# First cross-attention of a two-layer decoder: the shifted queries are made by VectorE instead of ScalarE and GpSimd

## The chip, the cores and the metric

The kernel runs on one core of a Trainium2 chip. The metric is the device time of one execution in microseconds (us). A core has five engines that run their own instruction streams and meet at semaphores: TensorE (PE in the profile; its weight loads are PEld), VectorE (DVE), ScalarE (ACT), GpSimd (POOL) and SyncE (SP), which issues most of the DMAs.

## The reference, cut to what matters

The input `x` has 16 batches of 128 rows and 256 columns. It passes six blocks with residual additions: attention, cross-attention, a mixture of 32 experts, a recurrent block, a second cross-attention, a mixture of 8 experts. The change lies in the second of them:

```python
    x = x + _L0_attn_ref(_layernorm(x, axis=-1), ...)
    x = x + _L0_xattn_ref(_layernorm(x, axis=-1), ctx_2048, ctx_2048)
    x = x + _L0_ffn_ref(_layernorm(x, axis=-1), ...)
    ...
    def _L0_xattn_ref(q, k, v):        # 8 heads of 16 rows, 256 queries and 256 keys per batch
        qh = q.reshape(b * h, d // h, m)
        kh = k.reshape(b * h, d // h, -1)
        vh = v.reshape(b * h, c // h, -1)
        scale = 1.0 / jnp.sqrt(jnp.asarray(d // h, dtype=q.dtype))
        qk = jnp.einsum('bdm,bdn->bmn', qh, kh) * scale
        sm = jax.nn.softmax(qk, axis=-1)
        ret = jnp.einsum('bmn,bcn->bcm', sm, vh)
        return ret.reshape(b, c, m)
```

## The kernel before

One batch is one 128 x 256 tile `x_sb[:, b, :]`. Its rows are the channels of the 8 heads, 16 rows each, and its columns are the queries. A head's product needs the 16 rows of that head alone, so the kernel works with 32-row groups `j` (0 to 3) and a parity `par`: group `j` with parity 0 is head 2j, with parity 1 head 2j + 1. In `c_qm[:, b % 2, par, :]` the rows of the other parity are zero. In `c_k` one of these idle rows is one instead. That row is used to subtract each query's largest score inside the second product.

The stage is a software pipeline of steps t, written out by hand on every engine; each engine works through its own list in order and waits on semaphores. Step t of TensorE (`cross0_tensor`, from L792) is, in this order:

- `scores(t, 0)` (matmuls of L809): scores of batch t, parity 0, queries in rows, for j = 0 to 3, in two halves, each j into a bank of its own;
- from t = 13 on, every fourth step, `rank_rows0` (L1345 to L1350), which belongs to the routing of the expert block that follows;
- `scores_T(t, 0)` (L832): the scores again, of batch t - 2, turned (keys in rows) and with the maximum already subtracted, from `c_k` and `c_q1`. Banks are handed round a ring of six (`ring0`). So group j = 2 may start only when the row maximum of batch t, parity 0, group 0 has been taken out of its bank, and j = 3 only after that of group 1. These are the waits on `max_ready` in L823 to L831;
- `weigh` (L785): the products of the exponentials `c_e` with the values and with ones, for batch t - 3, and after it `turn_rows0` (L1325);
- `scores(t, 1)`, more `weigh`, `route_logits0` (L1333), `scores_T(t, 1)`, `weigh`;
- `maxima(t)` (L845): two transposes that turn the row maxima of batch t into bank 3.

VectorE (`cross0_vector`, L954) takes the eight row maxima of batch t (L963, `row_max(t, par, j)`), and between them `attend` (L951: the weighted sum of batch t - 4 by the inverse), the moments of that batch (L437, L440, L442), and from t = 10 on pieces of the routing of the expert block (`route0_at`).

ScalarE (`cross0_scalar`, L915) starts a step with the logarithm of the sums (L909), then copies the turned maxima from bank 3 twice into `c_mx` (L924), each time multiplied by the column `one_row[:, par]`, which is one in a single row of each 32, then finishes the inverse (L913), and later takes the eight exponentials (L902).

GpSimd (`cross0_gpsimd`, L1035) waits for the two copies, then computes `c_q1 = c_qm - c_mx` for both parities at once (L1042), then adds the residual (`residual`, L1008), prepares the queries of batch t + 1 (`cross0_prepare`: L1022, L1025, L1031), pads the values of batch t - 2 (L1000), takes the reciprocal deviation (L448) and the scaled row for the experts (L1070). From t = 14 on it also sends rows to the expert buffers, four indirect DMAs for each batch (`send_slots`, L1530).

Of the kernel before, what the change touches and what calls it, by code (L numbers as in the profile page):

```python
# [15 lines left out]
ALU = mybir.AluOpType  # L16
ACT = mybir.ActivationFunctionType
AX = mybir.AxisListType

NB, T, D = 16, 128, 256  # L20
# [12 lines left out]
HX = 8  # L33
# [67 lines left out]
def await_count(eng, sem, count):  # L101

    if isinstance(count, int) and count <= 0:
        return
    eng.wait_ge(sem, count)  # L105
# [38 lines left out]
def decoder_kernel(nc, A, out):  # L144
    with ExitStack() as ctx:  # L145
        def keep(name, shape, dt=F32):
            return ctx.enter_context(nc.sbuf_tensor(name, shape, dt))
# [14 lines left out]
        def table(name, rows=128):  # L162
            at, width = CONST_AT[name]
            return const[0:rows, at:at + width]
# [19 lines left out]
        c_rm = keep("c_rm", [128, 2, 2])  # L184
        c_nm = keep("c_nm", [128, 2, 2])
        c_max = keep("c_max", [128, 2, 2, 2, 128])
        c_mx = keep("c_mx", [128, 2 * D])
        c_vT_in = keep("c_vT_in", [128, 2, 2, T])
        c_vT = keep("c_vT", [128, 2, 2, HX, 32])
        c_e = keep("c_e", [128, 2, 2, 4, 2 * D])  # L190
# [8 lines left out]

        cross = {k: [sem(f"c_{k}{i}") for i in range(m)] for k, m in (("ctx_in", 2), ("vT_in", 2))}  # L200
        cross |= {k: sem(f"c_{k}") for k in (
            "k_tiles", "qm_ready", "s_in_psum", "max_ready", "mT_in_psum", "mx_ready", "q1_ready",
            "sT_in_psum", "e_ready", "vT_ready", "pv_done", "inv_ready", "att_ready", "h_ready", "sqc_ready",
            "sq_ready", "ss_in_psum", "ss_ready", "inv_norm", "unit_ready")}
        pool_chain = Count(sem("pool_done"))
# [557 lines left out]
        def ring0(t, slot):  # L763

            return RING0[(16 * t + slot) % 6]
# [26 lines left out]
        def cross0_tensor(pe, done):  # L792
# [23 lines left out]

            def scores_T(t, par):
                b = t - 2
                if par == 0:
                    pe.wait_ge(S["q1_ready"], b + 1)  # L820
                for half in range(2):
                    for j in range(4):
                        if half == 0:  # L823
                            if par == 0 and j < 2:
                                await_count(pe, S["e_ready"], HX * (b - 1) + 7 + j)
                            elif par == 0:
                                await_count(pe, S["max_ready"], min(HX * t + 1 + j - 2, HX * NB))
                            elif j < 2:
                                await_count(pe, S["e_ready"], HX * b + 3 + j)
                            else:  # L830
                                await_count(pe, S["max_ready"], min(HX * t + 5 + j - 2, HX * NB))  # L831
                        mm = nc.tensor.matmul(  # L832
                            bank[:, ring0(t, 4 + 8 * par + j), half * D:half * D + D],
                            head_rows(c_k[:, b % 4, par, half * 128:half * 128 + 128], j),
                            head_rows(c_q1[:, b % 2, par, :], j), start=True, stop=True,
                            tile_position=(32 * j, 0))
                        if half == 1:
                            mm.then_inc(S["sT_in_psum"], 1)

            def maxima(t):  # L840
                pe.wait_ge(S["max_ready"], HX * t + HX)
                await_count(pe, S["mx_ready"], 2 * t)
                await_count(pe, m_s_ready, t - 5)
                for mh in range(2):
                    mm = nc.tensor.transpose(bank[:, 3, mh * 128:mh * 128 + 128], c_max[:, t % 2, 0, mh, :], ident)  # L845
                mm.then_inc(S["mT_in_psum"], 1)
# [68 lines left out]
        def cross0_scalar(act):  # L915
            S = cross
            for t in range(NB + 10):
                if 4 <= t < NB + 4:
                    inverse_log(act, t - 4, 0)
                if 1 <= t <= NB:  # L920
                    act.wait_ge(S["mT_in_psum"], t)
                    await_count(act, S["q1_ready"], t - 1)
                    for par in range(2):
                        nc.scalar.activation(c_mx[:, par * D:par * D + D], bank[:, 3, 0:D], ACT.Copy,  # L924
                                             scale=table("one_row")[:, par:par + 1]).then_inc(S["mx_ready"], 1)
                if 4 <= t < NB + 4:
                    inverse(act)
                if t == 2:
                    act.wait_ge(slots_zero, 16 * 9)
                if 2 <= t < NB + 2:  # L930
                    exps(act, t - 2, t - 2, [ring0(t, 4 + j) for j in range(4)], 0, DX ** -0.5)
                if t == NB + 3:
                    nc.scalar.preload_act_table(ACT.Sigmoid)
                    first_of_last(act)
                if 6 <= t < NB + 6:
                    keep_hT0(act, t - 6)
                if t in (NB + 3, NB + 4):
                    sigmoid0(act, t - NB - 3)
                if 6 <= t < NB + 6:
                    keep_scores(act, t - 6)  # L940
                if t >= NB + 5:
                    sigmoid0(act, t - NB - 3)
                if 2 <= t < NB + 2:
                    exps(act, t - 2, t - 2, [ring0(t, 12 + j) for j in range(4)], 1, DX ** -0.5)
            sigmoid0(act, 7)

        def attend(dve, b, c, pv, done):
# [6 lines left out]
        def cross0_vector(dve, done):  # L954
            S, count = cross, dve_chain

            def row_max(t, par, j):
                dve.wait_ge(S["s_in_psum"], HX * t + 4 * par + j + 1)
                if par == 0 and j == 0:
                    dve.wait_ge(pad_ready, 3)  # L960
                    await_count(dve, S["mT_in_psum"], t - 1)
                at = parity_rows(par, j)
                nc.vector.tensor_reduce(  # L963
                    c_max[:, t % 2, 0, :, at:at + 1],
                    bank[:, ring0(t, 8 * par + j), :].rearrange("p (a m) -> p a m", a=2),
                    AX.X, ALU.max).then_inc(S["max_ready"], 1)

            count.did(nc.vector.memset(r_seen[:, :], 0.0))
            for t in range(NB + 10):
                b = t - 4 if t < NB + 4 else -1  # L970
                for par in range(2):
                    for j in range(4):
                        if t < NB:
                            row_max(t, par, j)
                        if b >= 0 and par == 0 and j == 1:
                            attend(dve, b, b, 0, done)
                        if b >= 0 and par == 1 and j < 3:
                            if j == 0:
                                dve.wait_ge(x_ready, done + b + 1)
                            else:  # L980
                                count.sync(dve)
                            stats_part(dve, count, b, j)
                    route0_at(dve, t, par)
                    if t in HIDDEN0[par]:
                        hidden0(dve, HIDDEN0[par][t])
                if t in (NB + 6, NB + 8):
                    add0(dve, t - NB - 6)
                    add0(dve, t - NB - 5)
            hidden0(dve, 7)
            for q in range(4, 8):  # L990
                add0(dve, q)
# [25 lines left out]
        def cross0_prepare(pool, b):  # L1017
# [8 lines left out]
                                              ALU.mult, ALU.mult))  # L1026
            count.sync(pool)
            await_count(pool, S["s_in_psum"], HX * (b - 1))
            await_count(pool, S["q1_ready"], b - 1)
            for par in range(2):  # L1030
                nc.gpsimd.tensor_scalar(  # L1031
                    c_qm[:, b % 2, par, :], x_sb[:, b, :], c_rm[:, b % 2, par:par + 1],
# [2 lines left out]
        def cross0_gpsimd(pool, rdone):  # L1035
            S = cross
            for t in range(NB + 5):
                if 1 <= t <= NB:
                    pool.wait_ge(S["mx_ready"], 2 * t)
                    pool.wait_ge(S["qm_ready"], 2 * t)  # L1040
                    await_count(pool, S["sT_in_psum"], HX * (t - 2))
                    nc.gpsimd.tensor_tensor(  # L1042
                        c_q1[:, (t - 1) % 2].rearrange("p o m -> p (o m)"),
                        c_qm[:, (t - 1) % 2].rearrange("p o m -> p (o m)"), c_mx[:, :],
                        ALU.subtract).then_inc(S["q1_ready"], 1)
                if 4 <= t < NB + 4:
                    residual(pool, t - 4, t - 4)
                if 2 <= t + 1 < NB:
# [269 lines left out]

        def turn_rows0(pe, t, r):
            pe.wait_ge(m_h_ready, r + 1)  # L1320
            pe.wait_ge(cross["mx_ready"], 2 * min(t, NB))
            await_count(pe, m_s_ready, r)
            await_count(pe, r_taken, (t - RG - 5) // RG)
            for i in range(KT):
                mm = nc.tensor.transpose(bank[:, 3, i * T:(i + 1) * T], rows[:, r, i * 128:(i + 1) * 128], ident)  # L1325
            mm.then_inc(m_hT_in_psum, 1)
# [13 lines left out]

        def rank_rows0(pe, t, g):
            pe.wait_ge(m_hot_ready, g + 1)
            pe.wait_ge(cross["mx_ready"], 2 * min(t, NB))
            pe.wait_ge(m_s_ready, min(t - 6, NB))
            nc.tensor.matmul(m_ranks, table("before"), r_chosen[:, :, :], start=True, stop=False)  # L1345
            for b in range(RG - 1):
# [1077 lines left out]
```

## Time and profile before

| | us |
|---|---|
| median of 3 runs | 918.96 (918.38 to 922.68) |
| the profiled execution: its own time | 916.96 |
| the profiled execution: span of the core | 915.1 |
| TensorE busy | 774.9 (85%) |
| VectorE busy | 587.6 (64%) |
| ScalarE busy | 375.1 (41%) |
| GpSimd busy | 392.1 (43%) |
| first cross-attention, from the first L809 to about the last L832 | 206.8 to 391 of the span |

The span runs from the first to the last instruction of the core; the time of a run is a little longer. Busy shares are averages over six blocks with different limits, so the stage has to be read by itself: through the waits inside it and through a timeline of one step. In a timeline row the first number is the start, the second the time from there to the end of the last of the merged instructions, and a bracket gives the idle time of the engine before the row and what ended it.

### The profile page before, as it was taken

Reading aid. Unit: us, or ns where it says so; the run is one execution under the profiler, and the core shown is the slowest. Engines: PE = TensorE matmul, PEld = TensorE weight load, DVE = VectorE, ACT = ScalarE, POOL = GpSimd, SP = SyncE. Lnnn points to the kernel's source line nnn. Section 1 sums busy time; section 2 is a strip of 40 time slices with the busy share of each in tenths; the row PEclk is TensorE's granted clock in tenths of the full one; section 3 lists DMA queues with packets and bytes.
Section 4 is the critical chain, followed back from the end, with each engine's and each line's share of the span. In section 5 each row is a group of like instructions: output and inputs, shape, how many; then the busy total and the mean of one; then the engine's idle time right before and its main releaser. Section 6 shows DMA issues by size and latency. Waiting matters only on the chain. (4 is left out here: it accounts for less than half of the span.)

```text
span 915.1 us, 21765 instructions
## 1 busy us (share of the span) xinstructions
PE 774.9 (85%) x7619; PEld 486.5 (53%) x7619; DVE 587.6 (64%) x1812; ACT 375.1 (41%) x991; POOL 392.1 (43%) x540
## 2 busy tenths in 40 slices
PE   1899999888999999988829939888999999889980
PEld 0566666654555555545526526554455555458860
DVE  5878888836555677666617757886555575565554
ACT  1344444321545555630004323443577876214430
POOL 4100001104355556887635544553344465634550
PEclk9989999999999999999969968999799999789995
DMA  4991000002763011500019957320111111124437
GB/s 159 416 407 22 3 2 3 2 2 66 249 228 107 24 27 32 175 10 6 3 32 251 289 176 229 93 65 0 35 37 36 30 55 43 70 81 131 146 113 275
DMA packets 71498, 94.48 MB, mean 103 GB/s; under 512 B 12183, under 2 KB 62513, under 8 KB 70240
## 3 DMA queue, kind: packets, MB, share of 16 engines
q1 hardware_dynamic: 63376, 82.10, 27.5%
q0 software_dynamic: 8016, 11.00, 3.7%
q8 instruction: 63, 1.03, 0.5%
q14 instruction: 43, 0.35, 0.1%
HBM read 50.03 MB, written 52.77 MB: 112 GB/s over the span
## 5 line engine op out<-in xcount | busy, mean ns | idle before, releaser
L902 ACT ACTIVATE c_e<-bank 128x512 f32<-128x512 f32 x256 | 132.1, 602 | 76.1 <-PE bank L832 54.1
L448 POOL TENSOR_TENSOR rstd<-moments,minus_half 128x1 f32<-128x1 f32 x80 | 47.9, 599 | 190.6 <-DVE moments L442 190.2
L963 DVE TENSOR_REDUCE c_max<-bank 128x2 f32<-128x512 f32 x128 | 83.0, 682 | 60.3 <-PE bank L809 60.2
L1530 POOL DMA_INDIRECT xp_dram<-both,m_slot x64 | 63.6, 993 | 22.2 <-issue 18.5
L785 PE MATMUL bank<-c_e,c_vT 128*32 128x256 f32 x1024 | 68.5, 385 | 4.3 <-DVE c_att L951 4.2
L785 PE MATMUL bank<-c_e,const 128*32 128x256 f32 x1024 | 67.4, 380 | 0.0
L832 PE MATMUL bank<-c_q,c_k 32*128 32x256 f32 x512 | 57.2, 405 | 4.9 <-DVE c_max L963 4.8
L2207 POOL DMA_INDIRECT back_dram<-c_e,t_to x39 | 37.9, 973 | 41.5 <-DVE t_to L2161 29.7
L593 ACT ACTIVATE a_pT<-bank 76x512 f32<-76x512 f32 x64 | 32.7, 591 | 48.1 <-PE bank L520 48.1
L1042 POOL TENSOR_TENSOR c_q<-c_qm,c_mx 128x512 f32<-128x512 f32 x16 | 20.3, 1267 | 68.3 <-ACT c_mx L924 68.3
L785 PEld LDWEIGHTS bank<-c_e,c_vT 128*32 128x32 f32 x1024 | 27.1, 109 | 40.7 <-issue 29.1
L832 PEld LDWEIGHTS bank<-c_q,c_k 32*128 32x128 f32 x512 | 34.8, 183 | 20.0 <-DVE c_max L963 15.5
L1637 POOL DMA_INDIRECT back_dram<-c_e,d_to x32 | 29.1, 910 | 37.7 <-DVE d_to L1624 21.9
L785 PEld LDWEIGHTS bank<-c_e,const 128*32 128x32 f32 x1024 | 32.0, 110 | 23.7 <-issue 4.8
L951 DVE TENSOR_TENSOR c_att<-bank,c_inv 128x256 f32<-128x256 f32 x32 | 13.5, 420 | 44.9 <-ACT c_inv L913 44.9
L1008 POOL TENSOR_TENSOR x_sb<-c_att,x_sb 128x256 f32<-128x256 f32 x32 | 23.8, 744 | 42.9 <-DVE c_att L951 42.9
L809 PE MATMUL bank<-c_k,c_qm 32*128 32x256 f32 x512 | 38.5, 401 | 3.7 <-DVE c_max L963 2.1
L437 DVE BATCH_NORM_STATS2 bn<-x_sb 128x6 f32<-128x256 f32 x80 | 33.6, 420 | 11.5 <-POOL x_sb L1008 8.2
L2117 PE MATMUL bank<-wgu,m_hT 128*128 x156 | 40.4, 381 | 0.3 <-ACT m_hT L2140 0.3
L778 PE MATMUL bank<-const 128*128 128x512 f32 x74 | 40.3, 651 | 0.0
L2196 POOL DMA_INDIRECT xp_dram<-both,l_slot x32 | 32.0, 999 | 14.3 <-issue 7.5
L1131 PE MATMUL bank<-c_k 32*128 32x256 f32 x512 | 38.0, 407 | 0.0
(295 smaller groups left out, 1827.3 us busy)
## 6 DMA issues: line engine op xcount, KB each, us to landing
xp_dram<-c_e SPq DMA_DIRECT2D x8, 2048.0 KB, 23.0
both<-back_dram SPq DMA_DIRECT2D x24, 512.0 KB, 5.0
back_dram<-both SPq DMA_DIRECT2D x16, 512.0 KB, 4.3
wgu<-in_W_gu SPq DMA_DIRECT2D x32, 256.0 KB, 4.1
d_x<-xp_dram SPq DMA_DIRECT2D x39, 128.5 KB, 2.0
c_vT_in<-in_contextT SPq DMA_DIRECT2D x32, 128.0 KB, 2.2
wdn<-in_W_down SPq DMA_DIRECT2D x32, 128.0 KB, 4.4
xp_dram<-both SPq DMA_DIRECT2D x5, 536.0 KB, 4.6
```

The costliest lines, as they stand in the source:

```text
L437: count.did(nc.vector.bn_stats(bn6[:, way, :], x_sb[:, b, :]))
L448: nc.gpsimd.tensor_tensor(rstd[:, bass.ds(b, 1)], moments[:, b, 1:2], minus_half[:, 0:1], ALU.pow).then_inc(ready or rstd_ready, 1)
L778: nc.tensor.matmul(bank[:, free, :], ident, const[:, 0:512], start=True, stop=True)
L785: mm = nc.tensor.matmul(bank[32 * j:32 * j + 32, pv, den * D:den * D + D], w, c_e[:, b % 2, par, j, half * D:half * D + D], start=(par == ...
L809: mm = nc.tensor.matmul(bank[:, ring0(t, 8 * par + j), mh * D:mh * D + D], head_rows(c_qm[:, t % 2, par, mh * 128:mh * 128 + 128], j), hea ...
L832: mm = nc.tensor.matmul(bank[:, ring0(t, 4 + 8 * par + j), half * D:half * D + D], head_rows(c_k[:, b % 4, par, half * 128:half * 128 + 12 ...
L902: nc.scalar.activation(c_e[:, b % 2, par, j, :], bank[:, banks[j], :], ACT.Exp, scale=scale).then_inc(cross["e_ready"], 1)
L963: nc.vector.tensor_reduce(c_max[:, t % 2, 0, :, at:at + 1], bank[:, ring0(t, 8 * par + j), :].rearrange("p (a m) -> p a m", a=2), AX.X, AL ...
L1131: mm = nc.tensor.matmul(bank[:, ring1(t, 5 * par + j), half * D:half * D + D], head_rows(c_kn[:, b % 2, half * 128:half * 128 + 128], j), ...
L1530: pool.indirect_dma_start(out=xp_dram, out_offset=bass.IndirectOffsetOnAxis(ap=m_slot[:, b, k:k + 1], axis=0), in_=rows[:, b, :], in_offse ...
L2117: mm = nc.tensor.matmul(bank[:, 6 + (c - 1) % 2, 0:2 * I1], t_xT[:, (c - 1) % 2, t, :], wgu[:, bass.ds(expert[n - 1], 1), t, :], start=(t ...
L2207: pool.indirect_dma_start(out=back1_dram, out_offset=bass.IndirectOffsetOnAxis(ap=t_to[:, n % YBUF:n % YBUF + 1], axis=0), in_=t_y[:, n % ...
```

## The change

The two masked copies on ScalarE (L924) and the subtraction on GpSimd (L1042) go away, and with them the tile `c_mx` and the semaphore `mx_ready`. VectorE makes the shifted queries instead: `shift_queries(t - 1)` in step t, right behind the first row maximum of that step. It is two scalar_tensor_tensor operations, one for each parity, which read the turned maxima straight from bank 3: turned maxima times `one_row[:, par]`, minus `c_qm`. The sign of `c_q1` is thereby turned, and the exponential takes the scale with the opposite sign. `q1_ready` counts two for a batch now.

```diff
@@ cross0_tensor
             def scores_T(t, par):
                 b = t - 2
-                if par == 0:
-                    pe.wait_ge(S["q1_ready"], b + 1)
+                pe.wait_ge(S["q1_ready"], 2 * b + 1 + par)
@@
             def maxima(t):
                 pe.wait_ge(S["max_ready"], HX * t + HX)
-                await_count(pe, S["mx_ready"], 2 * t)
+                await_count(pe, S["q1_ready"], 2 * t)
@@ cross0_scalar
-                if 1 <= t <= NB:
-                    act.wait_ge(S["mT_in_psum"], t)
-                    await_count(act, S["q1_ready"], t - 1)
-                    for par in range(2):
-                        nc.scalar.activation(c_mx[:, par * D:par * D + D], bank[:, 3, 0:D], ACT.Copy,
-                                             scale=table("one_row")[:, par:par + 1]).then_inc(S["mx_ready"], 1)
...
-                    exps(act, t - 2, t - 2, [ring0(t, 4 + j) for j in range(4)], 0, DX ** -0.5)
+                    exps(act, t - 2, t - 2, [ring0(t, 4 + j) for j in range(4)], 0, -DX ** -0.5)
@@ cross0_vector
+            def shift_queries(b):
+                dve.wait_ge(S["mT_in_psum"], b + 1)
+                dve.wait_ge(S["qm_ready"], 2 * b + 2)
+                await_count(dve, S["sT_in_psum"], HX * (b - 1))
+                for par in range(2):
+                    nc.vector.scalar_tensor_tensor(
+                        c_q1[:, b % 2, par, :], bank[:, 3, 0:D], table("one_row")[:, par:par + 1],
+                        c_qm[:, b % 2, par, :], ALU.mult, ALU.subtract).then_inc(S["q1_ready"], 1)
@@
                         if t < NB:
                             row_max(t, par, j)
+                        if 1 <= t <= NB and par == 0 and j == 0:
+                            shift_queries(t - 1)
                         if b >= 0 and par == 0 and j == 1:
                             attend(dve, b, b, 0, done)
@@ cross0_prepare
-            await_count(pool, S["q1_ready"], b - 1)
+            await_count(pool, S["q1_ready"], 2 * (b - 1))
@@ cross0_gpsimd
-                if 1 <= t <= NB:
-                    pool.wait_ge(S["mx_ready"], 2 * t)
-                    pool.wait_ge(S["qm_ready"], 2 * t)
-                    await_count(pool, S["sT_in_psum"], HX * (t - 2))
-                    nc.gpsimd.tensor_tensor(
-                        c_q1[:, (t - 1) % 2].rearrange("p o m -> p (o m)"),
-                        c_qm[:, (t - 1) % 2].rearrange("p o m -> p (o m)"), c_mx[:, :],
-                        ALU.subtract).then_inc(S["q1_ready"], 1)
@@ turn_rows0, rank_rows0
-            pe.wait_ge(cross["mx_ready"], 2 * min(t, NB))
+            pe.wait_ge(cross["q1_ready"], 2 * min(t, NB))
```

VectorE in one step of the steady part, before (the names are the tiles; `x3` means three in a row):

```order
L442 TENSOR_TENSOR moments<-mean_var,zero_eps 128x2
L963 TENSOR_REDUCE c_max<-bank 128x2 x3
L951 TENSOR_TENSOR c_att<-bank,c_inv 128x256
L963 TENSOR_REDUCE c_max<-bank 128x2 x3
L437 BN_STATS bn<-x_sb 128x6
```

Of the first three reductions one still belongs to the step before. The same place in the changed kernel:

```order
L441 TENSOR_TENSOR moments<-mean_var,zero_eps 128x2
L955 TENSOR_REDUCE c_max<-bank 128x2 x2
L965 SCALAR_TENSOR_TENSOR c_q<-bank,const,c_qm 128x256 x2
L955 TENSOR_REDUCE c_max<-bank 128x2
L943 TENSOR_TENSOR c_att<-bank,c_inv 128x256
L955 TENSOR_REDUCE c_max<-bank 128x2 x3
L436 BN_STATS bn<-x_sb 128x6
```

The two new operations stand between the first and the second row maximum of the step; the second maximum, `attend` and everything behind are two operations later in the list.

GpSimd in one step, before:

```order
L1070 TENSOR_SCALAR both<-x_sb,moments,rstd 128x256
L1042 TENSOR_TENSOR c_q<-c_qm,c_mx 128x512
L1008 TENSOR_TENSOR x_sb<-c_att,x_sb 128x256
L1022 TENSOR_TENSOR c_rm<-rstd,const 128x2
L1025 TENSOR_SCALAR c_nm<-c_rm,moments 128x2
```

And in the changed kernel:

```order
L1065 TENSOR_SCALAR both<-x_sb,moments,rstd 128x256
L1011 TENSOR_TENSOR x_sb<-c_att,x_sb 128x256
L1025 TENSOR_TENSOR c_rm<-rstd,const 128x2
L1028 TENSOR_SCALAR c_nm<-c_rm,moments 128x2
L1034 TENSOR_SCALAR c_qm<-x_sb,c_rm,c_nm 128x256 x2
```

The subtraction is gone and the residual is first in the step. TensorE and SyncE issue the same instructions in the same order as before.

## Rows read from the trace of the kernel before

**Rows 1.** The page: the span, and TensorE's granted clock in 40 slices.
```profile
span 915.1 us, 21765 instructions
PEclk9989999999999999999969968999799999789995
```

**Rows 2.** Busy time by stretch: the stage, then one step (engines, PEclk, DMA share, GB/s).
```profile
206.80:395.00 188.20, 176.63 (x2131) 102.96 (x2134) 117.89 (x305) 94.73 (x214) 103.14 (x162) 1.00 0.34 111
286.50:297.55 11.05, 10.70 (x138) 6.41 (x137) 5.76 (x12) 6.07 (x15) 5.74 (x10) 1.00 0.10 25
```

**Rows 3.** TensorE's waits in the stage: us in total, times, longest.
```profile
PE bank L832 <- DVE c_max L963: 4.8, 14, 0.4
```

**Rows 4.** Timeline of the start of step t = 9: start, us, engine, line, operation, [idle].
```profile
297.55 1.15 PE L809 MATMUL bank<-c_k,c_qm 32*128 32x256 f32 x16
...
298.58 1.26 POOL L1042 TENSOR_TENSOR c_q<-c_qm,c_mx 128x512 f32<-128x512 f32 x1 [4.45 <-ACT c_mx L924]
298.71 1.29 DVE L963 TENSOR_REDUCE c_max<-bank 128x2 f32<-128x512 f32 x2 [3.18 <-PE bank L809]
...
299.46 1.72 PE L832 MATMUL bank<-c_q,c_k 32*128 32x256 f32 x12 [0.35 <-DVE c_max L963]
299.92 0.41 DVE L951 TENSOR_TENSOR c_att<-bank,c_inv 128x256 f32<-128x256 f32 x1
300.05 0.72 PEld L832 LDWEIGHTS bank<-c_q,c_k 32*128 32x128 f32 x10 [0.30 <-DVE c_max L963]
300.25 1.28 DVE L963 TENSOR_REDUCE c_max<-bank 128x2 f32<-128x512 f32 x2
```

**Rows 5.** The scalar_tensor_tensor of the self-attention: ns shortest/median/longest.
```profile
L653 DVE SCALAR_TENSOR_TENSOR a_q<-bank,const,a_qm x32: 473/478/486, 37.2 to 188.7; 128x256 f32<-128x256 f32 x32
```

**Rows 6.** Timeline of VectorE around the first two of them.
```profile
37.22 0.87 DVE L653 SCALAR_TENSOR_TENSOR a_q<-bank,const,a_qm 128x256 f32<-128x256 f32 x2
38.01 0.78 DVE L663 TENSOR_REDUCE a_top<-bank 128x8 f32<-128x608 f32 x1
```

**Rows 7.** Timeline at the end of step t = 1.
```profile
221.18 0.44 PE L845 MATMUL bank<-const,c_max 128*128 128x128 f32 x2 [0.27 <-DVE c_max L963]
```

**Rows 8.** Timeline at step t = 2 (GpSimd, SyncE) and at the start of t = 5.
```profile
225.61 0.53 POOL L1000 COPY c_vT<-c_vT_in 128x128 f32<-128x128 f32 x2
226.17 0.39 SPq L1089 DMA_DIRECT2D c_vT_in<-in_contextT  x1
...
253.69 1.15 PE L809 MATMUL bank<-c_k,c_qm 32*128 32x256 f32 x16 [1.53 <-DMA c_k<-in_context]
```

**Rows 9.** Timeline at the start of step t = 13.
```profile
343.82 0.49 PE L1345 MATMUL bank<-r_chosen,const 128*128 128x128 f32 x2
343.91 1.29 DVE L963 TENSOR_REDUCE c_max<-bank 128x2 f32<-128x512 f32 x2 [0.82 <-PE bank L809]
```

**Rows 10.** Timeline at the start of step t = 16.
```profile
377.14 0.84 ACT L924 ACTIVATE c_mx<-bank,const 128x256 f32<-128x256 f32 x2
...
378.07 1.28 POOL L1042 TENSOR_TENSOR c_q<-c_qm,c_mx 128x512 f32<-128x512 f32 x1 [1.03 <-ACT c_mx L924]
...
378.38 0.42 DVE L951 TENSOR_TENSOR c_att<-bank,c_inv 128x256 f32<-128x256 f32 x1 [1.91 <-ACT c_inv L913]
...
379.29 1.19 POOL L1008 TENSOR_TENSOR x_sb<-c_att,x_sb 128x256 f32<-128x256 f32 x1
```

**Rows 11.** Timeline of the tail of the stage, t = 19 to 21.
```profile
399.96 3.60 PE L1359 MATMUL bank<-h_all,m_wgu 128*128 128x512 f32 x8
...
405.57 0.43 DVE L437 BATCH_NORM_STATS2 bn<-x_sb 128x6 f32<-128x256 f32 x1 [3.34 <-POOL x_sb L1008]
...
411.33 5.16 PE L1359 MATMUL bank<-h_all,m_wgu 128*128 128x512 f32 x8 [2.41 <-DVE c_e L1415]
```

**Rows 12.** Busy time by stretch, columns as in rows 2: around two waits of TensorE.
```profile
250.00:254.00 4.00, 2.47 (x38) 1.30 (x37) 0.08 (x1) 3.10 (x8) 0.88 (x1) 1.00 0.25 59
411.40:416.40 5.00, 5.00 (x9) 2.24 (x10) 3.36 (x9) 0.00 (x0) 3.78 (x5) 0.71 0.04 7
```

More of the change, by code:

```diff
@@ L186, in decoder_kernel @@
         c_max = keep("c_max", [128, 2, 2, 2, 128])
-        c_mx = keep("c_mx", [128, 2 * D])
         c_vT_in = keep("c_vT_in", [128, 2, 2, T])
@@ L201, in decoder_kernel @@
         cross |= {k: sem(f"c_{k}") for k in (
-            "k_tiles", "qm_ready", "s_in_psum", "max_ready", "mT_in_psum", "mx_ready", "q1_ready",
+            "k_tiles", "qm_ready", "s_in_psum", "max_ready", "mT_in_psum", "q1_ready",
             "sT_in_psum", "e_ready", "vT_ready", "pv_done", "inv_ready", "att_ready", "h_ready", "sqc_ready",
@@ L943, in cross0_scalar @@
                 if 2 <= t < NB + 2:
-                    exps(act, t - 2, t - 2, [ring0(t, 12 + j) for j in range(4)], 1, DX ** -0.5)
+                    exps(act, t - 2, t - 2, [ring0(t, 12 + j) for j in range(4)], 1, -DX ** -0.5)
             sigmoid0(act, 7)
@@ L1342, in rank_rows0 @@
             pe.wait_ge(m_hot_ready, g + 1)
-            pe.wait_ge(cross["mx_ready"], 2 * min(t, NB))
+            pe.wait_ge(cross["q1_ready"], 2 * min(t, NB))
             pe.wait_ge(m_s_ready, min(t - 6, NB))
```

## The prediction

> **What bounds the kernel now.** I read the page first: the span is 915.1 us, and TensorE's clock is mostly at its full level [rows 1]. Shares of the whole span say nothing on one stage, so next the busy time by stretch. In the first cross-attention TensorE is busy 176.6 of 188.2 us, and in a steady step 10.70 of 11.05 us, against 5.76 for VectorE, 6.07 for ScalarE and 5.74 for GpSimd [rows 2]. The stage runs at the pace of TensorE, and anything that makes TensorE wait in a step lengthens the stage. All that is missing in the step is 0.35 us. The list of TensorE's waits names it: 14 waits of the turned scores (L832) for VectorE's row maxima (L963), 4.8 us in all, 0.4 at most [rows 3].
>
> The timeline of one step shows where that wait stands [rows 4]. `scores(t, 0)` starts at 297.55. VectorE, idle for 3.18 us, begins the first two maxima at 298.71, and both are done at 300.00; the start of one is 1.29 - 0.68 = 0.61 behind the other (an L963 alone takes 0.68). TensorE's `scores_T(t, 0)` has done j = 0 and 1, resumes at 299.46 with j = 2 (the first maximum is out of its bank), and loads the weights of j = 3 at 300.05, just behind the end of the second maximum. So the second maximum of a step ends the last wait of TensorE. The reader should keep this: VectorE has 5 us of idle time a step, but not between these two maxima.
>
> GpSimd's subtraction, in contrast, waited 4.45 us for its input and ends at 299.84 [rows 4], while TensorE wants its result one step later. The path that the change shortens has over 8 us of slack.
>
> **The two new operations.** The self-attention has the same operation in the same shape and from the same kinds of memory: 478 ns, 473 to 486 [rows 5]. Two of them start at 37.22 and the next VectorE operation at 38.01, so two cost 0.79 us in the queue [rows 6]. All that they wait for is done earlier: the transposes precede `scores(t, 0)` on TensorE's own list, `c_qm` and the old reader of `c_q1` are a step old. They run at once behind the first maximum and push the second by 0.79. Bounds: not under 0.61 for both, the start-to-start time of one maximum, which reads as many elements (512) from the banks as the two together, and not over 2 x 0.478 = 0.96, the two end to end. A gain is excluded, since they stand in the queue ahead of the awaited maximum. I take 0.79, since the row is the same operation.
>
> The Trainium skill, "VectorE: DVE Perf Modes", section "The DRAIN you can't avoid", says that the next VectorE operation doesn't start until the pipeline of the one before is empty. By that rule the pair would cost the full 0.96, and the sum below would be 14 x 0.17 = 2.4 us more. Rows 6 speak against it here, 0.79 measured, and I go by them.
>
> **Ordinary steps.** VectorE makes a shift in steps t = 1 to 16. In t = 2 to 12, 14 and 15 TensorE waits for the second maximum as in rows 4, so each is 0.79 longer. In t = 1 there is no turned product yet, but there VectorE's chain of eight maxima ends the step (TensorE waits 0.27 for the last of them at 221.18, behind padding matmuls) [rows 7], so 0.79 again. 14 steps x 0.79 = 11.06 us. Nothing else in the step can absorb it: the exponentials, `attend`, the residual and the later maxima all follow TensorE or this queue and move by the same 0.79.
>
> **Step 13.** `rank_rows0` stands between `scores(t, 0)` and `scores_T(t, 0)` and waits for bank 3 to be read. Before, ScalarE had read it long ago, and the matmuls began at 343.82, in VectorE's shadow: no wait for maxima in this step. Now they wait for both new operations: first maximum at 343.91, + 0.61 + 0.79 + the last 0.09 (0.478 - 0.395) + 0.06 for the semaphore = 345.46 [rows 9]. That is 1.64 us later, and the second maximum is done before TensorE asks for it. + 1.64.
>
> **Step 5.** TensorE waited 1.53 us for the keys at 253.69 [rows 8]. This load is tied to SyncE's queue, which was released at 226.17 by GpSimd's copy in step 2; that copy comes at most 0.79 (step 1) + 0.36 later (in the numbers of rows 4: the new operations end at 300.20, the subtraction ended at 299.84), so the keys land at most 1.15 later. TensorE arrives 4 x 0.79 = 3.16 later, that is 1.63 behind 253.69. The whole wait is absorbed: - 1.53. If the DMAs should slip with TensorE, nothing is.
>
> **Step 16 and the tail.** Here ScalarE's copies stood ahead of the inverse, and GpSimd's subtraction (378.07) ahead of the residual (379.29) [rows 10]. Now the pair starts at about 377.15 and ends at 378.03, `attend` starts at 377.95 (before 378.38), and the residual at about 378.45: 0.84 earlier. From there on GpSimd works without a pause on indirect DMAs, and VectorE waits 3.34 us for its residual at 405.57, which TensorE then waits for at 411.33 [rows 11]. - 0.84. Ends: 0 (another chain takes over) and 1.28 + 1.03 = 2.31 (subtraction and its wait both vanish). ScalarE's 16 x 0.84 us and the other 15 subtractions are hidden before and give nothing: TensorE's list of waits has none on either of them in this stage.
>
> **Sum.** 11.06 + 1.64 - 1.53 - 0.84 = + 10.3 us. The profiled execution took 916.96 (span 915.1 and 1.9 around it), so 927.3; the median of the runs is 2.0 above that execution, so I forecast 918.96 + 10.3 = 929.3. With the terms at their ends: low 14 x 0.61 + 1.46 - 1.53 - 2.31 = + 6.2, high 14 x 0.96 + 1.81 - 0 - 0 = + 15.3 (the step 13 term moves with the pair).
>
> **Rivals.**
> - *The clock falls.* TensorE's gap in the step grows from 0.35 to 1.14 us. At 411.33, after a gap of 2.41, eight matmuls took 5.16 us where eight took 3.60 at full clock, with a mean granted clock of 0.71 [rows 11, 12]: 1.56 us for a fall to the 1.2 GHz level. If every step fell, 13 x 1.56 = 20 us more: about 949. Against it: around the 1.53 us gap in step 5 the clock stayed at 1.00 with TensorE busy 2.47 of 4.00 us [rows 12]. The Trainium skill, "TensorE: Matmul & The Clock Gate", section "A second HAM failure mode: psum-queue depth-cycling", describes such short idle times between groups of matmuls that make the clock oscillate. That is the same mechanism, and rows 12 bear it out only for the long gap. Chance 0.07.
> - *Only half of the delay arrives.* The modelled ends of matmuls could hide slack in TensorE's queue, so that of each pair only one operation counts: about + 5, 924. For it: PEld shows short "issue" pauses that I don't account for. Against it: the resumptions at 299.46 and 300.05 follow the maxima within 0.1 us. Chance 0.12.
> - *VectorE becomes the bound in the routing steps.* From t = 10 on its idle time before the maxima is down to 0.82 at t = 13 [rows 9]. If the routing pieces push later maxima too, six steps cost up to 0.79 more: + 4.7, 934. Against it: TensorE is late by as much as VectorE. Chance 0.08.
> - *Not slower.* TensorE's wait is not on the path that ends the stage, because GpSimd is: 16 subtractions of 1.26 us leave it, and the tail from t = 16 to the last indirect DMA is its own queue. Then only the tail's gain shows, 0.84 to 2.31: 916.7 to 918.1. It decides if GpSimd is behind TensorE before t = 16. Against it: GpSimd idles 4.45 us in a steady step [rows 4] and still 1.03 at t = 16 [rows 10]. Chance 0.05.
>
> The forecast itself has 0.68, with a range of its own of 926 to 932.5.
>
> **Range and chances.** A change under 0.5% (4.6 us, 914.4 to 923.6) can't be told from none here. The range of 923 to 935 takes in the half delay and the busy VectorE; it leaves out the clock and the tail's gain. Slower by over 0.5%: 0.68 + 0.07 + 0.08 and half of the 0.12, 0.89. Within 0.5%: the other half of 0.12 and a part of 0.05, less the part of the former that lies just above the bound, 0.08. Faster: 0.03.
>
> **What would show it.** In the trace after: a steady step of 11.84 us instead of 11.05; TensorE's wait for the second maximum at j = 3 about 1.1 us (0.30 before); the new pair with 0.79 to the next start, directly behind the first maximum; the step 13 rank matmuls waiting for the pair; no wait for keys in step 5; the residual of step 16 directly behind `attend`; granted clock 1.00 in the stage. From the stage's end on, everything equal but later. The prediction is wrong if the step stays at 11.05, if the pair costs much under 0.79, or if the stage grows by 10 us and a later stage gives it back.

## The result, and the profile after

The changed kernel takes 942.33 us (median of 4 runs, 939.22 to 945.36). The kernel before, in runs beside it, takes 918.83 (918.38 to 922.68). The ratio is 1.0255, with a 95% interval of 1.0220 to 1.0291: slower by 23.5 us, where 10.3 were forecast and a range up to 935 given. The profiled execution took 939.22 us with a span of 937.4.

The page of the changed kernel, its span and TensorE's granted clock in 40 slices; the line that answers to it is in [rows 1]:

```profile
span 937.4 us, 21751 instructions
PEclk9989999989899898899997996999799999899995
```

The stage lies in slices 10 to 17. Before, each of these read 9; now four of the eight read 8. TensorE's clock falls inside the stage, again and again.

TensorE's waits in the stage (us in all, times, longest), to be read against [rows 3]:

```profile
PE bank L830 <- DVE c_max L955: 13.5, 26, 0.7
PE bank L1340 <- issue: 1.6, 1, 1.6
```

The turned scores now wait twice a step in 13 steps, 0.35 for the first maximum and 0.69 for the second (13 x 1.04 = 13.5), where 14 waits made 4.8 before. The rank matmuls of step 13, which waited for nothing, wait 1.6.

The new operations (ns shortest/median/longest), as in [rows 5]:

```profile
L965 DVE SCALAR_TENSOR_TENSOR c_q<-bank,const,c_qm x32: 474/476/484, 219.2 to 406.5; 128x256 f32<-128x256 f32 x32
```

The timeline of one step (t = 8) of the changed kernel; it answers to [rows 4]. It begins at `scores(t, 0)`; the last two rows are `scores(t, 1)` and the product behind it:

```profile
300.10 1.15 PE L808 MATMUL bank<-c_k,c_qm 32*128 32x256 f32 x16
...
301.26 0.69 DVE L955 TENSOR_REDUCE c_max<-bank 128x2 f32<-128x512 f32 x1 [3.18 <-PE bank L808]
301.87 0.87 DVE L965 SCALAR_TENSOR_TENSOR c_q<-bank,const,c_qm 128x256 f32<-128x256 f32 x2
...
302.01 0.69 PE L830 MATMUL bank<-c_q,c_k 32*128 32x256 f32 x2 [0.35 <-DVE c_max L955]
302.65 0.68 DVE L955 TENSOR_REDUCE c_max<-bank 128x2 f32<-128x512 f32 x1
...
303.39 0.72 PEld L830 LDWEIGHTS bank<-c_q,c_k 32*128 32x128 f32 x10 [1.09 <-DVE c_max L955]
303.39 1.13 PE L830 MATMUL bank<-c_q,c_k 32*128 32x256 f32 x10 [0.69 <-DVE c_max L955]
...
304.44 1.67 PE L784 MATMUL bank<-c_e,c_vT 128*32 128x256 f32 x16
...
306.66 1.87 PE L808 MATMUL bank<-c_k,c_qm 32*128 32x256 f32 x16
```

Down to 303.39 this is the forecast: the pair starts at 301.87, the second maximum 0.78 behind it, and the weights of j = 3 are loaded right behind that maximum after a gap of 1.09 (0.30 before). The last two rows are not the forecast. The same 16 matmuls took 1.07 and 1.15 us before ([rows 4] has the 1.15, the line below the 1.07); here they take 1.67 and 1.87, because the granted clock is at its lower level (1.2 GHz) for part of the time.

```profile
301.11 1.07 PE L785 MATMUL bank<-c_e,c_vT 128*32 128x256 f32 x16
```

Two steps of the changed kernel with the same gap (windows from transposes to transposes; columns as in [rows 2]), the first at t = 4, the second at t = 8:

```profile
251.50:263.00 11.50, 10.42 (x135) 5.78 (x131) 6.55 (x14) 4.93 (x10) 2.70 (x7) 1.00 0.67 255
299.70:313.15 13.45, 12.42 (x140) 7.08 (x136) 6.55 (x14) 5.52 (x13) 4.46 (x9) 0.87 0.08 21
```

And the whole stage, from the first transposes to the last, before and after:

```profile
213.79:376.67 162.88, 155.97 (x1875) 91.07 (x1875) 102.97 (x267) 82.61 (x186) 87.52 (x143) 1.00 0.32 107
```

```profile
217.09:405.60 188.51, 172.13 (x1875) 96.26 (x1875) 114.77 (x297) 72.56 (x156) 68.02 (x126) 0.91 0.27 93
```

The stage is 25.63 us longer, with the same 1875 matmul records but 16.2 us more of busy TensorE. A busy time that grows without a matmul more is the mark of a lower clock. The rest of the difference of the spans (22.3) lies outside: the first transposes come 3.3 later, and from the last transposes on the changed kernel is 6.6 shorter. Of that 0.84 is the tail's gain (below). For the rest, the part behind the stage has a clock of 0.93 in the changed kernel against 0.91 before, which no changed instruction stands behind.

Taken step by step, from transposes to transposes (a step's number is that of the transposes that end it):

| t | before | after | filled gap (below) |
|---|---|---|---|
| 1 | 7.39 | 8.18 | 8.17 |
| 2 | 9.06 | 13.08 | 9.84 |
| 3 | 10.80 | 13.17 | 11.59 |
| 4 | 10.68 | 11.47 | 11.47 |
| 5 | 12.29 | 11.47 | 11.47 |
| 6 | 11.06 | 11.84 | 11.84 |
| 7 to 9, each | 11.05 | 13.42 | 11.84 |
| 10 | 11.86 | 12.65 | 12.64 |
| 11 | 11.18 | 11.97 | 11.97 |
| 12 | 11.11 | 13.46 | 11.89 |
| 13 | 11.24 | 14.20 | 13.95 |
| 14 | 11.87 | 14.79 | 12.64 |
| 15 | 11.18 | 11.97 | 11.97 |

Where the clock held, the step is the old one + 0.78 or + 0.79, except t = 5, whose wait for the keys is gone. In eight steps (t = 2, 3, 7, 8, 9, 12, 13, 14) it did not hold, and each costs 1.1 to 3.2 us more than the filled gap (less the 0.87 that this one adds at t = 13, see e2).

### The profile page after: what moved, and what is told of

Read it like the earlier page. It is cut to its first block, busy times and chain, and to the rows that moved or that the text cites. A ratio compares the mean times of both kernels' runs of the same rounds, so it can differ in the third digit from the quotient of the medians.

```text
span 937.4 us, 21751 instructions
## 1 busy us (share of the span) xinstructions
PE 788.1 (84%) x7619; PEld 490.0 (52%) x7619; DVE 598.1 (64%) x1844; ACT 364.7 (39%) x959; POOL 373.0 (40%) x524
## 4 chain that ended last, share of the span: by engine, by line
PE 50%; DVE 18%; issue 12%; POOL 9%; DMA 5%; SPq 2%; ACT 2%; POOLq 0%; DVEq 0%; ACTq 0%
PE bank L784 10%; PE bank L808 4%; PE bank L2112 4%; PE bank L830 3%; PE bank L1126 3%; POOL xp_dram L1525 3%; PE bank L1545 3%; PE bank L2125 2%; DVE a_top L662 2%; POOL rstd L447 2%; PE bank L469 2%; DVE c_max L955 2%; PE bank L777 2%; PE bank L1150 1%; PE bank L1557 1%
## 5 line engine op out<-in xcount | busy, mean ns | idle before, releaser
L784 PE MATMUL bank<-c_e,c_vT 128*32 128x256 f32 x1024 | 73.8, 408 | 3.9 <-DVE c_att L943 3.8
L830 PE MATMUL bank<-c_q,c_k 32*128 32x256 f32 x512 | 58.7, 410 | 13.6 <-DVE c_max L955 13.5
L808 PE MATMUL bank<-c_k,c_qm 32*128 32x256 f32 x512 | 43.6, 447 | 3.0 <-DMA c_k<-in_context 2.1
L777 PE MATMUL bank<-const 128*128 128x512 f32 x74 | 43.6, 699 | 0.0
L943 DVE TENSOR_TENSOR c_att<-bank,c_inv 128x256 f32<-128x256 f32 x32 | 13.5, 421 | 45.2 <-ACT c_inv L911 45.2
L808 PEld LDWEIGHTS bank<-c_k,c_qm 32*128 32x128 f32 x512 | 27.4, 211 | 15.6 <-issue 10.6
```

The costliest lines, as they stand in the source:

```text
L777: nc.tensor.matmul(bank[:, free, :], ident, const[:, 0:512], start=True, stop=True)
L784: mm = nc.tensor.matmul(bank[32 * j:32 * j + 32, pv, den * D:den * D + D], w, c_e[:, b % 2, par, j, half * D:half * D + D], start=(par == ...
L808: mm = nc.tensor.matmul(bank[:, ring0(t, 8 * par + j), mh * D:mh * D + D], head_rows(c_qm[:, t % 2, par, mh * 128:mh * 128 + 128], j), hea ...
L830: mm = nc.tensor.matmul(bank[:, ring0(t, 4 + 8 * par + j), half * D:half * D + D], head_rows(c_k[:, b % 4, par, half * 128:half * 128 + 12 ...
```

## The experiments

Theory A: the pair, at its place in VectorE's queue, delays the second maximum by 0.79 a step, and the longer gap on TensorE makes the clock fall. Theory B, in its several forms: something else of the change costs the rest, for instance the moved work itself, the reversed sign, or the chip. Each kernel is measured beside the kernel before on the same chip, so the ratios, not the medians of different chips, are to be compared.

### e1: the pair behind the second maximum

```diff
-                        if 1 <= t <= NB and par == 0 and j == 0:
+                        if 1 <= t <= NB and par == 0 and j == 1:
                             shift_queries(t - 1)
```

> The changed kernel with the pair of operations one place later: behind the second row maximum of the step, ahead of the weighted sum. Theory A (place: the pair delays the second maximum, the gap in TensorE's queue grows to 1.1 us, and TensorE's clock falls in most steps): the gap is back at 0.35 us, steps are 11.05 us with a granted clock of 1.00, only step 13 is about 2.2 us longer (its rank matmuls wait for the pair); 917 to 921 us. Theory B (it is VectorE's added work, or the loss of ScalarE's and GpSimd's work, that slows the stage, wherever the pair stands): 935 to 942 us.

929.63 us (928.06 to 931.17) against 922.65, ratio 1.0077 (1.0024 to 1.0129). Its steady step begins like [rows 4], only with the pair in the place of `attend`:

```profile
295.12 1.72 PE L830 MATMUL bank<-c_q,c_k 32*128 32x256 f32 x12 [0.35 <-DVE c_max L955]
295.58 0.86 DVE L965 SCALAR_TENSOR_TENSOR c_q<-bank,const,c_qm 128x256 f32<-128x256 f32 x2
295.71 0.72 PEld L830 LDWEIGHTS bank<-c_q,c_k 32*128 32x128 f32 x10 [0.30 <-DVE c_max L955]
296.36 0.41 DVE L943 TENSOR_TENSOR c_att<-bank,c_inv 128x256 f32<-128x256 f32 x1
```

The time lies between the two theories: theory A expected 917 to 921, theory B 935 to 942. All the work that was moved is still done by VectorE, and the wait is again 0.30. The steady step is 11.20 us at full clock, 0.15 over before, because TensorE's next product waits a little for `attend`, which is now late. So the moved work costs little; its place between the two awaited maxima costs most. Most of what is left in this kernel is in two steps: t = 5 takes 15.37 and t = 13 takes 16.40, in both of which a longer wait (1.86 for the keys, 2.2 at the rank matmuls) is followed by a fall of the clock. Theory A had counted the second wait alone, and neither fall. The routing steps t = 10 and 14 are still 0.78 and 0.77 longer than before.

### e2: the gap filled

```diff
+                        for _ in range(4 if par == 0 and half == 0 and j == 2 and t < NB else 1):
                             mm = nc.tensor.matmul(... the first half of j = 2 ...)
```

> The changed kernel with the gap in TensorE's queue filled: the first matmul of group 2 of scores_T(t, 0) is issued four times in place of once (the same operands into the same place), so the result is the same. The pair still delays the second maximum by 0.79 us. Theory A (delay and clock are two prices, and the gap causes the second): the clock stays at 1.00 in the stage, steps are 11.84 us, 928 to 932 us. Rival C (the clock falls for another reason than this gap): half-clock stretches as in the changed kernel, 938 to 945 us.

931.93 us (929.62 to 935.53), ratio 1.0105 (1.0049 to 1.0161). The same matmul is repeated in the time in which TensorE would idle. One step of it, and then its whole stage, as windows:

```profile
306.15:318.00 11.85, 11.50 (x147) 7.39 (x143) 6.55 (x14) 5.41 (x13) 4.45 (x9) 1.00 0.09 23
218.10:393.06 174.96, 167.28 (x1959) 104.65 (x1959) 114.74 (x297) 72.00 (x156) 67.92 (x126) 1.00 0.29 100
```

No step got slower by the added matmuls, except t = 13, in which there is no gap at that place and they add 0.87 (2.43 us for the turned scores, 1.56 in the changed kernel). In this execution the clock stays at 1.00, and the last column of the table above is this kernel. It is the forecast, step by step; a second execution of the same kernel (e10) did not hold the clock to the end. The stage is 12.1 us over before, 11.2 without the 0.87.

### e3 and e4: two idle operations, and one, in the kernel before

```diff
                             row_max(t, par, j)
+                        if 1 <= t <= NB and par == 0 and j == 0:
+                            for i in range(2):                          # e4: range(1)
+                                nc.vector.tensor_reduce(c_idle[:, i:i + 1], const[:, 0:304], AX.X, ALU.max)
```

> The kernel before, with ScalarE's copies and GpSimd's subtraction in place, and two reductions of 304 elements of a constant table added on VectorE behind the first row maximum of steps 1 to 16 (about 0.39 us each in the queue, result unused). Theory A: the same delay, gap and clock as in the changed kernel without any of its moves; the rank matmuls of step 13 don't wait for it: 936 to 943 us. Theory B (the moves between the engines cost it): 919 to 931 us.

> As the kernel before with one such reduction in place of two: half the delay. If the clock falls only from the longer gap (0.35 us before, 1.1 us after), steps are 11.45 us at full clock: 919 + 14 x 0.39 - up to 1.5 = 923 to 925 us. If the clock falls in proportion to the delay: 928 to 932 us.

With two, 938.65 us (937.51 to 942.58), ratio 1.0182 (1.0127 to 1.0237). With one, 923.93 (919.58 to 929.01), ratio 1.0017 (0.9954 to 1.0079), which is no measurable difference. TensorE's waits for the maxima, first with two and then with one:

```profile
PE bank L833 <- DVE c_max L964: 13.3, 27, 0.7
```

```profile
PE bank L833 <- DVE c_max L964: 8.4, 27, 0.4
```

The kernel with two has every copy and subtraction where they were; only the delay is there (0.76 from the first idle reduction to the second maximum, 289.12 to 289.88). Its stage shows nearly the time and the clock of the changed kernel's:

```profile
215.60:403.83 188.23, 173.69 (x1876) 96.96 (x1874) 114.42 (x298) 82.78 (x186) 87.73 (x143) 0.90 0.28 96
```

So the delay alone makes most of the loss, without the moved work and without the turned sign. How nearly all of it is less sure than the two stages look: the profiled execution of e3 is the slowest of its four and that of the changed kernel the fastest. By the medians e3 is 16.0 us over the kernel before, the changed kernel 23.5 and, once more on this chip (e9), 21.2. The wait of the rank matmuls (1.6) is not in e3, and the intervals of e3 and e9 overlap. Half the delay makes far less than half of the loss. With one, ordinary steps are 11.43 at full clock (+ 0.38), and the clock falls at one place only, behind the keys of t = 5, where three gaps follow each other:

```profile
252.61 1.15 PE L810 MATMUL bank<-c_k,c_qm 32*128 32x256 f32 x16 [0.91 <-DMA c_k<-in_context]
...
254.53 0.69 PE L833 MATMUL bank<-c_q,c_k 32*128 32x256 f32 x2 [0.35 <-DVE c_max L964]
255.50 2.07 PE L833 MATMUL bank<-c_q,c_k 32*128 32x256 f32 x10 [0.28 <-DVE c_max L964]
```

The last ten took 1.13 us in other steps and take 2.07 here. The stage of that kernel is 170.69 us against 162.88.

### e5 and e7: a later place for the pair, and later inputs

The pair behind the third maximum, with the rank matmuls behind `scores_T(t, 0)`; e7 is e5 with the eight loads for a later block, which queue ahead of the keys of t = 5, issued at t = 9 in place of t = 4:

```diff
-                if ranked_at(t):
-                    rank_rows0(pe, t, (t - RG - 9) // RG)
                 if 2 <= t < NB + 2:
                     scores_T(t, 0)
+                if ranked_at(t):
+                    rank_rows0(pe, t, (t - RG - 9) // RG)
...
-                        if 1 <= t <= NB and par == 0 and j == 0:
+                        if 1 <= t <= NB and par == 0 and j == 2:
                             shift_queries(t - 1)
...
-                if t == 4:
+                if t == 9:                                              # e7 only
                     load_shift_inputs(sp)
```

> The changed kernel with the pair behind the third row maximum of the step (behind the weighted sum too), and the rank matmuls of steps 13, 17, 21 and 25 moved behind scores_T(t, 0) on TensorE's list. With the pair behind the second maximum the steady step was 11.20 us, since TensorE waited for the later weighted sum, and step 13 was 16.40. Theory A: steady steps of 11.05 us at a granted clock of 1.00, step 13 near 11.4, only the tail's gain of 0.8 us is left of the moves: 0.997 to 1.001 of the kernel before, whose own time moves with the clock after the key wait in step 5. Rival: the later fourth maximum or the later release of bank 3 makes TensorE wait in each step, 1.003 or more.

> As the former, and the eight loads for the recurrent block are issued in step 9 in place of step 4, so the keys of step 5 land some 5 us earlier. In the kernel with one dummy reduction the wait for these keys was followed by half clock for 6.8 us and a step of 14.81 us. If the wait starts that fall: step 5 takes 10.7 to 11.1 us always, 1.5 us less than the kernel before at least and up to 5: 0.994 to 0.998 of it, with less spread. If the wait only moves to another step: as the former.

e5 takes 926.62 us (923.57 to 932.71), ratio 1.0070 (1.0042 to 1.0099). Its steady steps are 11.05, exactly those of before: at this place the pair is free, as long as VectorE has nothing else to do. But t = 5 takes 17.18:

```profile
259.03 1.43 PE L808 MATMUL bank<-c_k,c_qm 32*128 32x256 f32 x16 [3.09 <-DMA c_k<-in_context]
260.21 3.65 PE L830 MATMUL bank<-c_q,c_k 32*128 32x256 f32 x16
```

and the steps with much routing on VectorE are late: 14.43 at t = 10, 14.70 and 14.46 at t = 13 and 14 (11.86, 11.24 and 11.87 before). At t = 10 and 14 the pair moves later maxima and TensorE waits for those, at t = 13 the rank matmuls wait 0.63, and the clock falls in all three. The ratio is above the 0.997 to 1.001 of theory A, though not by a wait in each step, as the rival had it. e7 has no key wait (t = 5 takes 10.69) and 924.01 us (918.89 to 926.77), ratio 1.0039 (1.0014 to 1.0063). Forecast were 0.994 to 0.998. It is still slower than before, by what t = 10, 13 and 14 cost (12.82, 13.11, 14.44), the first two by waits alone and only t = 14 with a fall of the clock.

### e8: the kernel before with later inputs

```diff
-                if t == 4:
+                if t == 9:
                     load_shift_inputs(sp)
```

> The kernel before with the same later issue of the eight loads and nothing else. If the key wait of step 5 is what costs, 0.995 to 0.998 of the kernel before; the former kernel is then better than this one by the tail's 0.8 us at most, less than can be measured.

918.48 us (913.46 to 922.97) against 920.32, ratio 0.9978 (0.9953 to 1.0004). The key wait of t = 5 is gone (10.69 instead of 12.29), the stage is 161.27 us, and the gain of 0.2% can't be told from none. It has the lowest ratio that was measured, and it doesn't contain the change.

### e9, e10 and e11: the changed kernel, the filled gap and a gap filled by half, on one chip

e9 is the changed kernel, e10 is e2 (the matmul is issued four times in all, not four times more), and e11 is e2 with two issues of the matmul instead of four.

> The changed kernel once more, beside the next two on one chip. Theory A (each ordinary step costs its 0.79 us, and the gap of about 1.1 us on TensorE at j=3 drops the granted clock in most steps, about 1.6 us a fall): 938 to 945 us, with some 25 to 40 us of the stage at half clock. Theory B (the lower time of the kernel with repeated matmuls came from the chip that it ran on, not from the filled gap): this kernel and the next come out equal on this chip.

> The changed kernel with the first half matmul of j=2 of scores_T(t,0) issued four times more in a row, which fills TensorE's wait for the second maximum. Theory A: the granted clock stays at 1.00 in the stage, every ordinary step is 11.84 us, the time 928 to 934 us, about 10 us under the changed kernel on the same chip. Theory B: no difference, 938 to 945 us for both.

> The changed kernel with that half matmul issued only once more: the wait that is left lies at about 0.9 us, between 0.74 us, with which the clock held in ordinary steps of the kernel with one added reduction, and 1.1 us, with which it fell. Theory A: either the clock holds (928 to 934 us) or it falls in some of the steps (932 to 940 us), not above the changed kernel. Theory B: as the changed kernel, 938 to 945 us.

e9: 943.60 us (938.50 to 947.12), ratio 1.0228 (1.0158 to 1.0298). e10: 931.14 (929.96 to 934.11), ratio 1.0101 (1.0044 to 1.0157). e11: 940.78 (935.59 to 943.92), ratio 1.0221 (1.0159 to 1.0283). Filling the gap takes 12.5 us off on the same chip, so the chip isn't the cause. Filling a part of it brings 2.8 us, which can't be told from nothing, and is just above the 932 to 940 that theory A expected for falls in some of the steps: the profiled execution of e11, the fastest of its four, has four steps with a fall (t = 8, 10, 11 and 15), and the others took longer. Two neighbouring steps of it, with the same matmuls and the same waits:

```profile
281.75:293.60 11.85, 11.25 (x142) 6.78 (x138) 6.54 (x14) 5.41 (x13) 4.46 (x9) 1.00 0.29 102
293.60:308.40 14.80, 14.20 (x143) 7.54 (x139) 6.54 (x14) 5.35 (x13) 4.46 (x9) 0.77 0.07 19
```

Two things here went against theory A in its simple form. In e11 the gap that is left (0.25 on TensorE, 0.66 on its weight loads) is no longer than in e4 (0.28 and 0.68), yet the clock falls in e11's ordinary steps and not in e4's. And the profiled execution of e10, the slowest of its four, has four falls as well, from t = 10 on, where e2 had none:

```profile
215.59:397.76 182.17, 174.73 (x1958) 108.31 (x1958) 114.73 (x297) 72.44 (x156) 68.02 (x126) 0.95 0.28 96
```

So the clock doesn't depend on the length of this one gap alone, and with the gap filled in a step of 11.84 us it can still fall.

e9 shows the same from another side. Its profiled execution again has eight steps with a fall, but not the same ones: the clock held at t = 2 and 3 (9.84 and 11.59) and fell at t = 4 and 6 (12.99 and 13.37). The waits are those of the changed kernel, so in which steps the clock falls varies between executions of one program.

## Why the prediction was wrong, by its own steps

- **What bounds the stage.** Right. TensorE sets the pace, and the second maximum ends its last wait: e3 brings most of the loss about by that delay alone, and e1 takes most of it away.
- **The cost of the pair.** Forecast 0.79 by [rows 6]; measured 0.78, and 0.79 in the step. The drain rule of the Trainium skill, weighed in the prediction at 0.96, is again not what this pair shows. The same section, "The DRAIN you can't avoid" of "VectorE: DVE Perf Modes", adds that a next operation that is not held starts earlier, which the prediction left out; with 0.39 us from one start to the next for operations of 0.476 the trace agrees with that addition.
- **Ordinary steps.** Forecast 14 x 0.79 with a step of 11.84; in e2, and in the changed kernel where the clock held, 11.84 in the steady part and + 0.78 or + 0.79 at the others.
- **Step 13.** Forecast + 1.64. The rank matmuls start 2.74 behind `scores(t, 0)`, before 1.07: + 1.67. The whole step at full clock is + 1.84 (13.95 in e2, less its 0.87, for 11.24), as the turned scores behind them take 1.56 instead of 1.25.
- **Step 5.** Forecast - 1.53, the whole key wait absorbed. 12.29 became 11.47, which is 0.79 more than 10.68 and 1.61 less than the step with the wait + 0.79. Right, here and in e2, where the clock held. In e1 and e5 the keys came as late as 1.86 and 3.09 behind TensorE's arrival, so the load is less firmly tied than the prediction took it to be. It also overlooked what the keys queue behind: with the eight loads for the later block issued at t = 9 (e8), the wait is gone.
- **The tail.** Forecast - 0.84. The residual of t = 16 starts 1.82 behind the last transposes (405.60), before 2.62 ([rows 10], 379.29 behind 376.67), and the last residual of the stage 27.24 behind them, before 28.08 (404.75): - 0.84 to the end of the stage.

```profile
407.42 1.11 POOL L1011 TENSOR_TENSOR x_sb<-c_att,x_sb 128x256 f32<-128x256 f32 x1 [1.45 <-DVE c_att L943]
...
432.84 0.74 POOL L1011 TENSOR_TENSOR x_sb<-c_att,x_sb 128x256 f32<-128x256 f32 x1
```

- **The clock: the step that failed.** The sum took the granted clock as 1.00 throughout, and the rival "the clock falls" had a chance of 0.07. It is what happened. Inside the stage the terms give 11.06 + 1.64 - 1.53 = 11.2 us, and 11.2 is what e2 shows; the other 14.4 of the 25.6 are the clock. The rival had even the size of one fall about right (1.56 from [rows 11, 12]; here 13.42 - 11.84 = 1.58), but counted 13 where eight steps fell, t = 2 and 14 by more than one unit.

How the evidence was misread can be seen in [rows 12]. The prediction had one wait of 1.53 us behind which the clock stayed at 1.00, and read it as harmless, for a gap of 1.14 in every step. The window itself was cut too short to say so: it ends at 254.00, 0.31 behind the end of that wait, while in e4 the first slow matmuls start at 255.50, 2.89 behind theirs. That the clock did hold is shown by the whole stage at 1.00 [rows 2]. But the experiments show that it doesn't follow for the change. The key wait of t = 5 left the clock at full level at 1.53 (before) and was followed by a fall at 1.86 (e1) and 3.09 (e5), and at 0.91 when two short gaps followed it (e4). And a gap of 0.69, far shorter than 1.53, brings falls when it returns each step behind the 0.35. One harmless instance at one place says little of thirteen. The price of being wrong was known (20 us, twice the forecast itself), which was reason enough for more than 0.07 and for a range that reached to it.

The section "A second HAM failure mode: psum-queue depth-cycling" of the Trainium skill's page "TensorE: Matmul & The Clock Gate" describes what came: short idle times between groups of matmuls, bank by bank, and a clock that goes back and forth. The trace agrees: the clock falls and rises in eight steps, in seven of them with gaps of 0.35 and 0.69 us and at t = 13 behind the 1.6 of the rank matmuls.

The other rivals are out: the delay arrives whole (against "only half"), GpSimd doesn't bound the stage (against "not slower"), and in the changed kernel the routing steps t = 10 and 11 have just + 0.79. "VectorE becomes the bound in the routing steps" is what happens in e5 and e7, with the pair behind the third maximum.

What stays open: why the clock held at t = 4 to 6 and at t = 10 and 11, and fell at t = 7 to 9, with the same waits in each; why e9 fell in other steps; why e11 falls where e4 doesn't; and why the clock fell in e10 at t = 10 to 13 and in e2 at none. e2 and e10 are one kernel, and so are the changed kernel and e9, so a part of it varies between executions. The 3.3 us by which the first transposes come later are there before any changed operation could act. At the end of the self-attention the clock falls once before and twice in the changed kernel. Its last eight matmuls at the second of these places, in the changed kernel (clock 0.72 from 204 to 210 us):

```profile
205.59 1.92 PE L502 MATMUL bank<-wo,a_oT 128*128 128x256 f32 x4 [1.42 <-DVE a_oT L644]
207.31 2.83 PE L777 MATMUL bank<-const 128*128 128x512 f32 x4
```

And before (1.00 in the same stretch):

```profile
203.99 1.13 PE L503 MATMUL bank<-wo,a_oT 128*128 128x256 f32 x4 [1.41 <-DVE a_oT L645]
204.96 1.88 PE L778 MATMUL bank<-const 128*128 128x512 f32 x4
```

Over the profiled executions of all kernels here these transposes lie between 211.81 and 219.83, 213.79 and 214.35 in the two whose pair isn't moved nor delayed. That part wasn't looked into further.

## What to carry to other kernels

On TensorE a small wait that returned each step had two prices here: the added waiting, 11.2 us in the stage, and the clock, 14.4. Work out the second beside the first, and don't clear it by a single wait that did no harm. Before work is moved onto an engine with idle time, look where in its queue it lands: here 5 us of idle time a step were there, but the 0.79 stood between two results for which TensorE waits, while two maxima later they would have cost nothing in a steady step.

## What the runs showed of the hardware

- A gap of 0.69 us at j = 3, behind one of 0.35, in steps of 11.47 to 11.84 us where the clock held: granted clock 1.00 at t = 4 and 0.87 at t = 8, 1.58 us for such a fall. With 0.28 in place of 0.69 (e4) no ordinary step fell in the profiled execution; with 0.25 there (e11) four did.
- Which steps fall differs between two executions of one program: t = 2, 3, 7, 8, 9, 12, 13 and 14 in one, t = 4, 6, 7, 8, 9, 12, 13 and 14 in the other (e9).
- Repeated matmuls in the gap kept the clock up in the whole stage of e2 and up to t = 9 in e10. They cost nothing where TensorE would wait anyway, and 0.87 us where it would not; net they gave 12.5 us back, more than the whole direct delay.
- Two idle reductions of 304 elements each (0.76 us together in the queue) bring 16.0 us by the medians, most of what the real work brings (21.2 on the same chip), so a delay can be tested ahead of the change that would bring it.
